# Attention and a recurrent layer over eight groups: other orders on every engine, and softmax sums over half the columns

### What does this kernel compute?

```
attn = einsum('bkhd,bnhd->bhkn', q, kmat) / DH
attn = softmax(where(full_mask, attn, -inf))
out  = einsum('bhkn,bnhd->bkhd', attn, v) @ out_w + out_b + residual
x    = gelu(rmsnorm(out) @ mlp_w1 + b1) @ mlp_w2 + b2 + residual
...
xa = ln(x); w,k,v,r,g = projections of xa mixed with the token before
out_t = r_t (u k_t v_t + s);  s = k_t v_t + w_t * s          # per head, over 64 tokens
x = x + groupnorm(out) * silu(g) @ Wo.T                       # variance over 8 channels
x = x + sigmoid(..) * (square(relu(ln(x)..)) @ fWv.T)
```

### Which lines change?

Each engine's order within a pass is another one, and the banks are given out anew. The sums of probabilities are made first, in `attend`, with two 0/1 blocks over 64 columns each that add up in PSUM: they come out already picked, and VectorE takes their reciprocal straight from PSUM. The 1/sqrt of the group norm is a power on GpSimd, its widening is on ScalarE. The first x, `out_w` and `w2` are loaded behind the first stacks, and one of two fills of `k_stack` is on GpSimd.

```diff
 
 
 BANK_USES = [
-    ["S0", "S4", "nT", "ST3", "ST5", "den1", "v0", "m0", "mlp0"],
-    ["S1", "S5", "ST0", "num0", "ST6", "q", "v1", "m1", "mlp1"],
-    ["S2", "S6", "ST1", "den0", "ST7", "k0", "out", "m2"],
-    ["S3", "S7", "ST2", "ST4", "num1", "k1", "norm", "m3"],
+    ["S0", "S4", "nT", "ST3", "ST5", "q", "m0", "mlp0"],
...
         q_bias = sb("q_bias", [P, H])
         gn_half = sb("gn_half", [P, 2, H])
-        power = sb("power", [P, TT])
-        ones = sb("ones", [P, 32])
+        power = sb("power", [P, TT * NH1])
+        ones = sb("ones", [P, 2, 32])
         table = sb("table", [1, 1])
         mask_i = sb("mask_i", [B, L], i32)
...
                 sp.dma_start(dst, io[name].rearrange("p h c -> p (h c)")).then_inc(kv_w_in, 16)
             sp.dma_start(mask_i[:, :], io["mask"]).then_inc(mask_in, 16)
-            load_x(0)
-            for dst, name in L0_LATER:
-                sp.dma_start(dst[:], io[name]).then_inc(l0_w, 16)
+            sp.dma_start(ident[:, :], io["ident"]).then_inc(l0_w, 16)
             sp.wait_ge(setup, SETUP)
             sp.dma_start(mask_rows, mask[:, :].bitcast(f32)).then_inc(mask_out, 16)
             sp.dma_start(q_stack[1:2, :, :, :, :].rearrange("o n b a l -> o (n b a l)").bitcast(f32),
@@ -350,7 +349,10 @@
             sp.dma_start(k_stack[0:1, :, :].rearrange("o n k -> o (n k)").bitcast(f32),
                          one_row[:, :].bitcast(f32)).then_inc(row_in, 16)
             stacks(0)
+            load_x(0)
             load_h(1)
+            for dst, name in L0_LATER:
+                sp.dma_start(dst[:], io[name]).then_inc(l0_w, 16)
             for dst, k, m in w1_parts:
                 sp.dma_start(dst[:, :, :].rearrange("p h t -> p (h t)"),
                              io["w1"][:, k, m * 2 * T:(m + 1) * 2 * T]).then_inc(w1_in, 16)
...
             def attend(h, g):
                 taken(pe, f"ST{R * h + R - 1}", g)
-                taken(pe, "v1", g - 1)
-                for use in ("num", "den"):
-                    room(pe, f"{use}{h}", g)
-                    for b in range(GB):
+                if h == 0:
+                    taken(pe, "v1", g - 1)
+                room(pe, f"den{h}", g)
+                for b in range(GB):
+                    for a in range(2):
                         for r in range(R):
-                            w = v_tok[:, b, h * P + r * 32:h * P + (r + 1) * 32] if use == "num" else ones[:, :]
-                            last = mm(psum(f"{use}{h}")[32 * r:32 * r + 32, b * P:(b + 1) * P], w,
-                                      prob_T[:, r, b, :, :], start=True, stop=True)
-                    filled(last, f"{use}{h}")
+                            last = mm(psum(f"den{h}")[32 * r:32 * r + 32, b * L:(b + 1) * L], ones[:, a, :],
+                                      prob_T[:, r, b, a, :], start=a == 0, stop=a == 1)
+                filled(last, f"den{h}")
+                room(pe, f"num{h}", g)
+                for b in range(GB):
+                    for r in range(R):
+                        last = mm(psum(f"num{h}")[32 * r:32 * r + 32, b * P:(b + 1) * P],
+                                  v_tok[:, b, h * P + r * 32:h * P + (r + 1) * 32],
+                                  prob_T[:, r, b, :, :], start=True, stop=True)
+                filled(last, f"num{h}")
 
             def out_proj(g):
+                if first(g):
+                    pe.wait_ge(l0_w, 16 * (1 + len(L0_LATER)))
                 pe.wait_ge(att_done, g * H + H)
...
                 if b: turn_xa(g1)
-                if a: scores(0, g0); scores(1, g0)
                 if c: turn_rstd(g2)
-                if a: scores(2, g0)
+                if a: scores(2, g0); scores(3, g0); scores(4, g0); scores(5, g0)
                 if b:
                     if first(g1):
                         pe.wait_ge(l1_w, 16 * len(L1_LOADS))
                         pe.wait_ge(l1_const, L1_CONST)
                     maa(g1)
-                if a: scores(3, g0); scores(4, g0)
+                if a: scores(6, g0); scores(7, g0)
                 if b: mix_pair(MIX_ORDER[0:2], g1)
                 if c: w_out(g2)
-                if a: scores(5, g0)
                 if b: mix_pair(MIX_ORDER[2:4], g1)
-                if a: scores(6, g0); scores(7, g0)
+                if a: turn_max(g0)
                 if b: proj("v", 2, wv, g1); proj("k", 1, wk, g1)
-                if a: turn_max(g0)
                 if b: mix_gate(g1); proj("r", 3, wr, g1); decay1(g1)
                 if c: turn_xc(g2)
+                if b: decay2(g1); v_centred(g1); bonus_sum(g1); v_rep(0, g1)
                 if a: scores_T(0, g0); scores_T(1, g0)
-                if b: decay2(g1)
-                if a: scores_T(2, g0)
-                if b: v_centred(g1)
-                if a: scores_T(3, g0)
-                if b: bonus_sum(g1); v_rep(0, g1)
+                if b: v_rep(1, g1)
+                if a: scores_T(2, g0); scores_T(3, g0)
                 if c: ffn_key(g2)
-                if b: v_rep(1, g1)
-                if a: attend(0, g0); scores_T(4, g0)
+                if a: attend(0, g0); scores_T(4, g0); scores_T(5, g0)
                 if b: v_rep(2, g1)
-                if a: scores_T(5, g0); scores_T(6, g0)
-                if b: v_rep(3, g1)
-                if a: scores_T(7, g0)
+                if a: scores_T(6, g0); scores_T(7, g0)
                 if ahead: q_proj(g0 + 1)
-                if b: v_rep(4, g1)
                 if c: ffn_recept(g2)
                 if a: attend(1, g0)
+                if b: v_rep(3, g1)
+                if ahead: k_proj(0, g0 + 1)
+                if b: v_rep(4, g1)
+                if ahead: k_proj(1, g0 + 1)
                 if b: v_rep(5, g1)
-                if ahead: k_proj(0, g0 + 1); k_proj(1, g0 + 1)
-                if b: v_rep(6, g1)
+                if a: out_proj(g0)
                 if c: ffn_value(g2)
-                if b: v_rep(7, g1)
-                if a: out_proj(g0)
-                if ahead: v_proj(0, g0 + 1); v_proj(1, g0 + 1)
+                if b: v_rep(6, g1); gate_proj(g1); v_rep(7, g1)
                 if a: turn_norm(g0)
-                if b: gate_proj(g1)
-                if a: mlp_up(0, g0); mlp_up(1, g0)
                 if b: y_sum(0, g1)
-                if a: mlp_up(2, g0); mlp_up(3, g0)
+                if a: mlp_up(0, g0); mlp_up(1, g0); mlp_up(2, g0); mlp_up(3, g0)
                 if b: y_sum(1, g1)
                 if a: mlp_down(0, g0, range(FC // 2))
                 if b: y_centred(g1)
                 if a: mlp_down(0, g0, range(FC // 2, FC))
                 if b: variance(g1)
                 if a: mlp_down(1, g0)
...
 
             def pick(h, g):
-                for i, use in enumerate(("num", "den")):
-                    full(act, f"{use}{h}", g)
-                    last = fn(picked[:, i, :, :], psum(f"{use}{h}")[:, :].rearrange("p (b a l) -> p b a l", a=2, l=L)
-                              [:, :, 0, :], ACT.Copy, scale=parity[:, 0:1])
-                last.then_inc(picked_done, 1)
+                full(act, f"num{h}", g)
+                fn(picked[:, 0, :, :], psum(f"num{h}")[:, :].rearrange("p (b a l) -> p b a l", a=2, l=L)[:, :, 0, :],
+                   ACT.Copy, scale=parity[:, 0:1]).then_inc(picked_done, 1)
 
...
+                act.wait_ge(gpow_done, g + 1)
+                fn(g_wide.rearrange("p t (n s) -> p (t n) s", s=S),
+                   g_rstd[:, :].unsqueeze(2).broadcast_to([P, TT * NH1, S]), ACT.Copy).then_inc(gwide_done, 1)
+
             def exp_table():
...
                 if ahead: h_high(g0 + 1)
+                if a: max_T(g0)
                 if b: v_high(g1); keep("k", k1[:, :, :, :], g1)
-                if a: max_T(g0)
                 if b: keep("r", r1[:, :, :, :], g1); decay_tanh(g1)
                 if c: ln_affine("xc", xc, LN2W, LN2B, g2)
-                if a: exps(0, g0)
-                if b: decays(g1)
-                if a: exps(1, g0)
-                if b: keep("vc", v_c[:, :], g1)
-                if a: exps(2, g0); exps(3, g0)
+                if b: decays(g1); keep("vc", v_c[:, :], g1)
+                if a: exps(0, g0); exps(1, g0); exps(2, g0); exps(3, g0)
                 if c: xr_high(g2); relu_square(g2)
                 if a: pick(0, g0)
...
 
             def first_states(g):
                 if not first(g):
...
                 if b: add_xa(MIX_ORDER[0], g1); add_xa(MIX_ORDER[1], g1)
+                if c: ln_power(1, g2)
+                if b: add_xa(MIX_ORDER[2], g1); add_xa(MIX_ORDER[3], g1); add_xa(MIX_ORDER[4], g1)
                 if a and not final(g0): h_low(g0 + 1)
-                if b: add_xa(MIX_ORDER[2], g1); add_xa(MIX_ORDER[3], g1)
-                if c: ln_power(1, g2)
-                if b: add_xa(MIX_ORDER[4], g1)
                 if a: residual_mlp(g0, par); residual_out(g0)
                 if b: first_states(g1)
                 if c: xr_low(g2)
-                if b: read_state(0, g1); read_state(1, g1); mg_low(g1)
-                if b:
```

(155 more changed lines are left out.)

### What does the profiler show before the change?

One profiled execution on the slowest core, in us unless ns is written; L12 is line 12 of the kernel. 1 busy time (PEld: TensorE's weight loads), 2 busy tenths in 40 slices (PEclk: granted clock), 3 DMA queues, 4 the chain that ended last, 5 costly groups with the idle time before them and its releaser, 6 DMA issues.

```text
span 782.5 us, 10832 instructions
## 1 busy us (share of the span) xinstructions
PE 618.7 (79%) x3992; PEld 487.7 (62%) x3992; DVE 460.1 (59%) x848; ACT 254.9 (33%) x504; POOL 236.8 (30%) x181
## 2 busy tenths in 40 slices
PE   4058779888897879788898879787979887969544
PEld 3057757666587658677576658665767655846223
DVE  6024255856586567656585658646675658446832
ACT  3014413342253216342434316322534143413011
POOL 3020014331435034413443052513432234213601
PEclk9558858998899889998899889998999889868857
DMA  6985800760048000920075003800093000000000
GB/s 196 107 290 48 91 0 28 63 75 1 28 40 85 28 17 12 108 40 1 28 72 77 0 28 32 90 27 0 3 97 54 0 2 1 15 1 0 14 0 14
DMA packets 43765, 35.47 MB, mean 45 GB/s; under 512 B 28112, under 2 KB 33936, under 8 KB 43600
## 3 DMA queue, kind: packets, MB, share of 16 engines
q1 hardware_dynamic: 43152, 34.58, 32.0%
q10 hardware_dynamic: 576, 0.42, 0.2%
HBM read 13.71 MB, written 2.11 MB: 20 GB/s over the span
## 4 chain that ended last, share of the span: by engine, by line
issue 32%; PE 32%; DVE 17%; POOL 12%; ACT 3%; DMA 2%; SPq 0%; POOLq 0%; DVEq 0%; ACTq 0%
POOL kv L1029 5%; DVE kv L1220 4%; PE bank L392 4%; PE bank L533 3%; PE bank L411 3%; POOL kv L1014 2%; PE bank L469 2%; PE bank L402 2%; DVE kv L1216 2%; PE bank L522 2%; PE bank L420 2%; PE bank L486 2%; PE bank L498 2%; POOL rstd_ln L1002 1%; POOL h_lo L997 1%
## 5 line engine op out<-in xcount | busy, mean ns | idle before, releaser
L1029 POOL TENSOR_TENSOR kv<-r,kv 128x512 f32<-128x512 f32 x64 | 101.8, 1604 | 51.8 <-DVE kv L1220 51.8
L1220 DVE TENSOR_TENSOR_SCAN kv<-w_sh,kv 128x512 f32<-128x512 f32 x64 | 89.0, 1391 | 2.2
L1014 POOL TENSOR_TENSOR kv<-kv,xa 128x512 f32<-128x512 f32 x32 | 37.5, 1176 | 107.4 <-DVE kv L1185 107.3
L469 PE MATMUL bank<-k_stack,q_stack 128*128 128x128 f32 x256 | 50.9, 358 | 19.7 <-issue 19.7
L469 PEld LDWEIGHTS bank<-k_stack,q_stack 128*128 128x128 f32 x256 | 46.0, 265 | 27.3 <-issue 26.8
L533 PE MATMUL bank<-w,prob_T 128*128 128x256 f32 x256 | 60.2, 384 | 0.0
L533 PEld LDWEIGHTS bank<-w,prob_T 128*128 128x128 f32 x256 | 47.5, 190 | 14.7 <-issue 9.2
L1080 DVE TENSOR_REDUCE nmax<-bank 128x4 f32<-128x512 f32 x64 | 42.4, 683 | 21.3 <-PE bank L469 21.3
L1002 POOL TENSOR_TENSOR rstd_ln<-vare,power 128x2 f32<-128x2 f32 x16 | 11.1, 696 | 121.1 <-DVE vare L1153 121.1
L486 PEld LDWEIGHTS bank<-q_stack,k_stack 128*128 128x128 f32 x256 | 36.1, 201 | 15.8 <-DMA q_stack<-nmax_T 7.2
L486 PE MATMUL bank<-q_stack,k_stack 128*128 128x128 f32 x256 | 39.6, 287 | 8.0 <-DMA q_stack<-nmax_T 6.5
(11 more groups left out here) (196 smaller groups left out, 1445.9 us busy)
## 6 DMA issues: line engine op xcount, KB each, us to landing
k_stack<-k_hi SPq DMA_DIRECT2D x32, 256.0 KB, 11.6
h_T<-in_h_T SPq DMA_DIRECT2D x8, 512.0 KB, 3.7
q_stack<-n_hi SPq DMA_DIRECT2D x32, 128.0 KB, 5.1
k_stack<-k_lo SPq DMA_DIRECT2D x16, 256.0 KB, 13.8
x_tok<-in_x SPq DMA_DIRECT2D x8, 256.0 KB, 2.9
q_stack<-n_lo SPq DMA_DIRECT2D x16, 128.0 KB, 7.5
out<-o SPq DMA_DIRECT2D x8, 256.0 KB, 2.2
w<-in_w SPq DMA_DIRECT2D x1, 1024.0 KB, 7.4
```

The costliest lines, as they stand in the source:

```text
L469: last = mm(psum(f"S{n}")[:, b * KEYS:(b + 1) * KEYS], q_stack[:, n, b, :, :].rearrange("p a l -> p (a l)"), k_stack[:, n, b * KEYS:(b + 1 ...
L1014: tt(m, m, xa[:, :, :, 1:L + 1].rearrange("p h b l -> p (h b) l"), add).then_inc(mixed_done, 1)
L1029: tt(states, r1[:, :, :, :].rearrange("p h b l -> p (h b) l"), states, mult).then_inc(rs_done, 1)
L1220: nc.vector.tensor_tensor_scan(states, w_sh[:, :, :, :].rearrange("p h b l -> p (h b l)"), states, 0.0, mult, add).then_inc(state_done, 1)
```

### How fast was the old version?

| | before |
|---|---|
| median of 3 runs | 787.9 us (783.88 to 791.49) |
| profiled execution | 784.71 us, span 782.5 us |
| TensorE matmul (PE) busy | 618.7 us (79%) |
| VectorE (DVE) busy | 460.1 us (59%) |
| ScalarE (ACT) busy | 254.9 us (33%) |
| GpSimd (POOL) busy | 236.8 us (30%) |
| mean granted TensorE clock | 0.852 |

### What did the forecast say?

The prediction took TensorE to set the pace, busy 78.3 of 90 us against VectorE's 56.7. It summed 787.9 - 30 (waits) - 5 (clock) + 8 (half-column sums) - 4 (start) = 757 us, range 732 to 783.

### Faster or slower?

New time over old: 1.039, so slower.

| | before | after |
|---|---|---|
| median | 786.4 us (783.88 to 791.49) | 818.9 us (815.04 to 828.18) |
| ratio | | 1.039, 95% interval 1.030 to 1.047 |
| profiled execution, span | 784.71, 782.5 us | 815.04, 813.2 us |
| PE, DVE busy | 618.7, 460.1 us | 617.6, 454.1 us |
| ACT, POOL busy | 254.9, 236.8 us | 251.1, 311.8 us |

The kernel became 3.9% slower. One of the four runs of the kernel after, 828.18 us, was in a slower state of the chip and is left out of the ratio; the other three have a median of 816.6 us. Only GpSimd's busy time grew: by 75 us.

The account below looks back on a forecast made before the run.

Parts of the forecast that it names:

- Its own case for the other side: Whole kernel: doubled matmuls cost their full 17 us, waits only move; about 797 us; slower by over 1%: chance 0.09.
- the clock's 5: TensorE's clock in the pass, 0.88: fewer stops should hold it a little higher, saving another 5 us.
- the Newton steps leave VectorE, which is not the limit: In a pass, Newton steps, one pick and one select leave VectorE and ScalarE, not the limit; no term in the sum.
- 30 us of waits: TensorE's waits for xh, maxima and RMS-normed rows: new orders put ready work ahead, recovering some 30 of 56 us.
- 8 us for twice as many matmuls: Half-column sums on TensorE: busy time doubles if issue and weights set the cost; at most 17 us, 8 put in.
- Four us were forecast for the first scores: At the start, one memset less and 1.5 MB less queued ahead of the stacks bring them perhaps 4 us sooner.

### Why was the prediction wrong?

The prediction was 757 us, faster; measured were 818.9 us against 786.4, slower by 3.9%. Its own case for the other side, 797 us with doubled matmuls at full price and waits that only move, didn't hold the cause either (and its terms, 787.9 + 17 - 4, make 801, or 796 with the clock's 5).

**The main cause: the power on GpSimd.** The change computes 1/sqrt of the group norm's variance, 128x64 values, as a power on GpSimd: 10.55 us, once for each of the eight groups. With a multiplication in its place, which makes the factor wrong, and all else as changed the kernel took 746.7 us; with the Newton steps back on VectorE 748.9 us; the power put alone into the old kernel made it 836.2 us against 788.4. All three are runs, and they agree on the cause: the power costs 48 us in the old order and some 70 in the new one (1.039 of the kernel before with it, 0.950 without).

**The step that failed.** The prediction said that the Newton steps leave VectorE, which is not the limit, and stopped there. That much was right: with the multiplication, so without Newton steps, the kernel was no faster than with them. It never asked what comes in their place, on which engine, and who waits behind it. The term was left out of the sum; its true size in this order is about +70 us. The trace of before held the warning: the same operation on 128x2 values took 0.70 us, where a plain product of 128x512 took 1.2 to 1.6 us (groups of 290 to 380 us: busy us, mean ns):

```profile
L1002 POOL TENSOR_TENSOR rstd_ln<-vare,power 128x2 f32<-128x2 f32 x2 | 1.4, 696 | 11.5 <-DVE vare L1153 11.5
L1014 POOL TENSOR_TENSOR kv<-kv,xa 128x512 f32<-128x512 f32 x4 | 4.7, 1176 | 12.8 <-DVE kv L1185 12.8
```

Two columns that cost half as much as 512 make 64 columns suspect. From the two sizes, 0.70 us for 2 and 10.55 for 64, each column costs (10.55 - 0.70) / 62 = 0.16 us, where the product of 64 columns took 0.32 us in all. The Newton steps that it replaced ended 3.3 us behind the variance (347.07 to 350.33 in one pass), the widening copy included.

**Why an idle engine's 10.55 us count.** GpSimd was busy only 30% of the time before and 38% after, but the short power of the layer norm (0.70 us) stands behind the long one in its queue, and xh, the layer-normed rows with which the next pass's recurrence opens, hang on the short one, and its transpose on them. TensorE stood 43.8 us for xh over the span (6.7 us with the Newton steps back), and 11.6 us for the widened factor in the drain. Putting the short power first made it worse, 846.8 us: then ScalarE's widening and TensorE's transpose, also queued in order, held up what came behind them.

**The clock adds nearly as much again.** TensorE's granted clock was 1.00 before such a stop of 5 us and 0.50, the 1.2 GHz level, for 8 to some 17 us behind it. With the Newton steps back PE's busy time for the same 4504 matmuls falls from 617.6 to 586.5 us, and its idle time from 195.6 to 160.2 us. So of the 66.5 us between the two profiled spans 31 are matmuls that ran slower and 35 are standing still. In the old order it was otherwise: there the power left the busy time where it was (618.7 and 619.6 us), since that order already had three stops in each pass, of up to 3.3 us, and a mean clock of 0.852. So the power costs more in the new order because it also takes back what that order gains by the clock; that this is the whole difference of some 20 us is argued from these figures and has no run of its own. The Trainium skill, "TensorE: Matmul & The Clock Gate", section "What's actually happening", says that the throttled state is the default and that activity releases it; the trace agrees: in the six passes the clock fell to 0.50 in each such stop and came back to 1.00 after 8 to 17 us of work behind it.

**The orders: the direction right, the terms mis-sized.** The prediction gave the new orders 30 us of waits and 5 us of clock. With Newton steps and full-column sums, so with the orders, the banks and the changed start alone, the kernel took 740.9 us against 788.4: 47.5 us (no run holds these three apart). PE's wait for the maxima vanished, that for the RMS-normed rows fell from 15.5 to 2.1 us, and the mean clock went from 0.852 to 0.901. The clock was the part that was sized too small: PE's busy time fell from 618.7 to 584.0 us, by 35, for the same 3992 matmuls, where 5 us were forecast. The waits were sized too large: PE's idle time fell only from 163.8 to 153.5 us, by 10, where 30 were forecast, since new waits came, 18.9 us from 100 to 640 us for the bank behind the gate the largest of them. That the two add up to near the forecast is partly luck.

**The half-column sums: the figure right by luck, the reason wrong.** The prediction put in 8 us for twice as many matmuls. They cost nothing (11.0 us against 10.8 in 360 us), so here the columns set the time. The sums do cost 8 us, 748.9 against 740.9. By the trace it goes to a PSUM bank that a 1.73 us reciprocal holds where a 0.47 us select did: TensorE's wait for that bank was 11.1 us against 3.5. This is read from the traces; it has no run of its own.

**The start: sized too large.** Four us were forecast for the first scores; they came 1.2 us earlier (39.1 against 40.3), and with full-column sums and Newton steps at 41.7 us, later than before. The first reading of the variance, 2.6 us earlier, stands behind a pass in the new order and says little of the start.

**The sum with the measured terms:** 786.4 - 47.5 (orders, clock, start) + 8 (sums) + 70 (power) = 817, against 818.9 measured. Each term is the difference between two of the runs that lead from before to after, so the sum closes by construction and proves nothing more.

### What carries over to other kernels?

When a change takes work off one engine, write down what arrives on the other: the operation, its size and its price from a row, and scale a small row of the same operation by its size before trusting it. Then ask which short instruction stands behind it in the in-order queue, since an engine at 30% busy can still hold up the one that sets the pace. Before reading PSUM with a slow operation, look who fills that bank next.

### What did the hardware show?

- A power on GpSimd took 0.70 us for 128x2 and 10.55 us for 128x64; a product of 128x64 took 0.32 us. The Trainium skill, "GPSIMD Engine Reference", section "Elementwise — side-by-side cycle accounting", measures about 2.6 cycles per element for a sum of two tensors. It names no figure for a power. No run here shows GpSimd's clock, so the cycles can't be set against the trace; what the trace shows is that the power took 33 times as long as the product of the same size.
- Float32 matmuls with a 32-column weight, four side by side in the array, took almost the same time as 640 records of 64 columns and as 320 of 128: 11.0 and 10.8 us.
- Behind a stop of 5 us TensorE worked 8 to some 17 us at half clock. Taking the power's stops out of the new order gave nearly as much through the clock (31 us) as through the idle time (35 us); putting them into the old order, which had other stops in each pass, cost 51 us of idle time and 1 us of busy time.
